# Output weights fetched in turn 30, bias rows in turn 36, three buffers of turned outputs, and the third projection in banks of its own

## The edit

Wo is put into the columns of `vt` that heads 0 to 5 have used up (the first 768 of each tile), with one layout for the host's array to fit, and is fetched in turn 30. The matmuls read it as two blocks of 256 columns. The bias rows b1 go where Wo was, four fetches in turn 36. The hidden tile moves to `stg`. There are three buffers of turned outputs; the second is fetched in turn 38 and the third in turn 39. The third projection writes banks 2 and 3, and VectorE evicts it before `z_norm(1)`. The store of the outputs of turn 36 is issued by ScalarE at the start of turn 38, not by SyncE in turn 37.

```diff
-        WO = [xT[:, h * 1024:(h + 1) * 1024] for h in range(8)]
-        OTL = [wts[:, 2048:3072], wts[:, 5120:6144]]
+        VT3 = vt[:].rearrange("p (t n) -> p t n", n=1024)
+        OTL = [wts[:, 2048:3072], xT[:, 9 * 1024:10 * 1024], wts[:, 5120:6144]]
...
-        HID, N2TM, JH = vt[:, 0:8192].bitcast(F32), vt[:, 8192:12288], vt[:, 16384:18432]
+        HID, N2TM, JH = stg[:, 0:4096], vt[:, 11 * 1024:15 * 1024], xT[:, 16 * 1024:18 * 1024]
...
+        def wo(h8, half):
+            t, off = divmod((2 * h8 + half) * 512, 768)
+            if off == 512:
+                return vt[:, t * 1024 + 512:t * 1024 + 1536].rearrange("p (b n) -> p b n", n=512)[:, :, 0:256]
+            return vt[:, t * 1024 + off:t * 1024 + off + 512].rearrange("p (b n) -> p b n", n=256)
...
-        B1B, B2 = stg[:, 0:4096], stg[:, 4096:5120]
+        B1B, B2 = xT[:, 0:8192].bitcast(F32), stg[:, 4096:5120]
...  SyncE, turn 38 and 39
                     load_o(0)
+                    sp.wait_ge(gate_mm, NU - 2)
+                    sp.wait_ge(key_mm, NU - 2)
+                    sp.wait_ge(qry_mm, NQ - 2)
+                    load_o(1)
-                if u >= 1 and has_q(u - 1):
+                if u >= 1 and has_q(u - 1) and u - 1 != NU - NSG:
                     store_o(u - 1)
...
                     sp.wait_ge(qry_mm, NQ)
-                    load_o(1)
+                    load_o(2)
...
             def refill(t):
-                sp.wait_ge(a_mm, t - 1)
-                load_o(t)
+                if t + 1 < PT:
+                    sp.wait_ge(a_mm, t - 1)
+                    load_o(t + 1)
                 sp.wait_ge(a_sq, t - 1)
                 load_x(t)
...  GpSimd's queue
-                if u == NU - UH:
...
-                    pool.dma_start(out=xT[:, 0:6144].rearrange("p (h n) -> p h n", h=6),
-                                   in_=dwo[0:768, :].rearrange("(h p) n -> p h n", p=128)).then_inc(ld_wo, 16)
+                if u == 6 * UH:
+                    pool.wait_ge(val_rk, 6 * UH)
+                    pool.dma_start(out=VT3[:, 0:10, 0:768], in_=dwo[:, 0:7680].rearrange("p (t n) -> p t n", n=768)
+                                   ).then_inc(ld_wo, 16)
+                    pool.dma_start(out=VT3[:, 10, 0:512], in_=dwo[:, 7680:8192]).then_inc(ld_wo, 16)
                 if u == NU - UH + 1:
...
-                    pool.dma_start(out=xT[:, 6144:8192].rearrange("p (h n) -> p h n", h=2),
-                                   in_=dwo[768:1024, :].rearrange("(h p) n -> p h n", p=128)).then_inc(ld_wo, 16)
+                    for k in range(4):
+                        pool.dma_start(out=B1B[:, k * 1024:(k + 1) * 1024], in_=db1[:, k * 1024:(k + 1) * 1024]
+                                       ).then_inc(ld_b1[k], 16)
...  TensorE
             def out_proj(t):
-                pe.wait_ge(ld_o[t % 2], 16 * (t // 2 + 1))
-                if t >= 2:
+                pe.wait_ge(ld_o[t % 3], 16 * (t // 3 + 1))
+                if t >= 3:
                     pe.wait_ge(a_ev, 2 * t)
+                first = (0, 4, 2)[t] if t < 3 else 4
...  ffn1
                 if 8 * t + s >= 4:
                     pe.wait_ge(f_ev1, 8 * t + s - 3)
+                elif s == 2:
+                    pe.wait_ge(a_ev, 6)
...
             out_proj(1)
-            out_proj(2)
-            pe.wait_ge(a_ev, 2)
             pe.wait_ge(nrm_cl, NU + 1)
             pe.wait_ge(qry_sq, NQ)
             pe.wait_ge(qry_dec, NQ)
+            out_proj(2)
+            pe.wait_ge(a_ev, 2)
...  ScalarE, at the head of a turn
+                if u == NU - 2:
+                    m = qn(NU - NSG)
+                    act.wait_ge(o_ev, m + 1)
+                    act.dma_start(out=od[:, 0:4, (H8 - 1) * 128:H8 * 128],
+                                  in_=OST[m % 2].rearrange("p (t n) -> p t n", n=128)).then_inc(st_o[m % 2], 16)
...  VectorE
             z_norm(0)
             z_var(1)
+            z_evict(2)
             z_norm(1)
...
-                if t + 3 < PT:
+                if 3 <= t + 3 < PT:
                     z_evict(t + 3)
```

More of the change, by code:

```diff
@@ L35, in build_program @@
     dwv = nc.dram_tensor("wv", [128, H8 * D], F32, kind="ExternalInput").ap()
-    dwo = nc.dram_tensor("wo", [H8 * 128, D], F32, kind="ExternalInput").ap()
+    dwo = nc.dram_tensor("wo", [128, H8 * D], F32, kind="ExternalInput").ap()
     dw1t = nc.dram_tensor("w1t", [D, FF], F32, kind="ExternalInput").ap()
@@ L80, in build_program @@
         ld_b1 = [sem(f"ld_b1{i}") for i in range(4)]
-        ld_o = [sem("ld_o0"), sem("ld_o1")]
+        ld_o = [sem("ld_o0"), sem("ld_o1"), sem("ld_o2")]
         ld_xt = [sem("ld_xt0"), sem("ld_xt1")]
@@ L151, in build_program @@
         WVf = tern[:, 49152:65536].bitcast(BF16)
-        WO = [xT[:, h * 1024:(h + 1) * 1024] for h in range(8)]
-        OTL = [wts[:, 2048:3072], wts[:, 5120:6144]]
+        VT3 = vt[:].rearrange("p (t n) -> p t n", n=1024)
+        OTL = [wts[:, 2048:3072], xT[:, 9 * 1024:10 * 1024], wts[:, 5120:6144]]
         N1T = [xT[:, k * 1024:(k + 1) * 1024] for k in (10, 11)]
         N1S, JO = [xT[:, k * 1024:(k + 1) * 1024] for k in (12, 13)]
-        HID, N2TM, JH = vt[:, 0:8192].bitcast(F32), vt[:, 8192:12288], vt[:, 16384:18432]
-        N2F = [[vt[:, 12288 + k * 1024:12288 + (k + 1) * 1024] for k in range(4)],
+        HID, N2TM, JH = stg[:, 0:4096], vt[:, 11 * 1024:15 * 1024], xT[:, 16 * 1024:18 * 1024]
+        N2F = [[vt[:, 15 * 1024:16 * 1024], vt[:, 16 * 1024:17 * 1024], vt[:, 17 * 1024:18 * 1024], xT[:, 8 * 1024:9 * 1024]],
                [xT[:, 14 * 1024:15 * 1024], xT[:, 15 * 1024:16 * 1024], below[:, 0:1024], below[:, 1024:2048]]]
+        def wo(h8, half):
[3 more added lines that the diff above has]
+            return vt[:, t * 1024 + off:t * 1024 + off + 512].rearrange("p (b n) -> p b n", n=256)
         XT = [wts[:, 0:2048].bitcast(F32), wts[:, 3072:5120].bitcast(F32)]
@@ L307, in load_o @@
                 sp.wait_ge(st_o[m % 2], 16 * (m // 2 + 1))
-                sp.dma_start_transpose(out=OTL[t % 2].rearrange("p (h n) -> p h n", h=8),
-                                       in_=d_o[t * 128:(t + 1) * 128, :]).then_inc(ld_o[t % 2], 16)
+                sp.dma_start_transpose(out=OTL[t % 3].rearrange("p (h n) -> p h n", h=8),
+                                       in_=d_o[t * 128:(t + 1) * 128, :]).then_inc(ld_o[t % 3], 16)
             def load_x(t):
@@ L485, in _ @@
                     load_w(h + 2)
-                if u == NU - UH:
-                    pool.wait_ge(gate_mm, u + 2)
-                    pool.wait_ge(key_mm, u + 2)
-                    pool.wait_ge(qry_mm, qn(u + 1) + 1)
-                    pool.dma_start(out=xT[:, 0:6144].rearrange("p (h n) -> p h n", h=6),
-                                   in_=dwo[0:768, :].rearrange("(h p) n -> p h n", p=128)).then_inc(ld_wo, 16)
+                if u == 6 * UH:
[3 more added lines that the diff above has]
+                    pool.dma_start(out=VT3[:, 10, 0:512], in_=dwo[:, 7680:8192]).then_inc(ld_wo, 16)
                 if u == NU - UH + 1:
@@ L495, in _ @@
                     pool.wait_ge(qry_mm, qn(u + 1) + 1)
-                    pool.dma_start(out=xT[:, 6144:8192].rearrange("p (h n) -> p h n", h=2),
-                                   in_=dwo[768:1024, :].rearrange("(h p) n -> p h n", p=128)).then_inc(ld_wo, 16)
[L499 to L504, removed]
+                    for k in range(4):
+                        pool.dma_start(out=B1B[:, k * 1024:(k + 1) * 1024], in_=db1[:, k * 1024:(k + 1) * 1024]
+                                       ).then_inc(ld_b1[k], 16)
+            pool.wait_ge(t_ok, ORDER_L[max(j for j in range(4, len(ORDER_L), 6))][1] + 1)
             pool.dma_start(out=B2, in_=db2[:]).then_inc(ld_b2, 16)
@@ L629, in out_proj @@
             def out_proj(t):
-                pe.wait_ge(ld_o[t % 2], 16 * (t // 2 + 1))
-                if t >= 2:
+                pe.wait_ge(ld_o[t % 3], 16 * (t // 3 + 1))
+                if t >= 3:
                     pe.wait_ge(a_ev, 2 * t)
+                first = (0, 4, 2)[t] if t < 3 else 4
                 for half in range(2):
                     for h8 in range(8):
-                        mm = pe.matmul(ps[(4 if t else 0) + half][:, 0:512], OTL[t % 2][:, h8 * 128:(h8 + 1) * 128],
-                                       WO[h8][:, half * 512:half * 512 + 512], start=(h8 == 0), stop=(h8 == 7))
+                        mm = pe.matmul(ps[first + half][:, 0:512].rearrange("p (b n) -> p b n", n=256),
+                                       OTL[t % 3][:, h8 * 128:(h8 + 1) * 128], wo(h8, half),
+                                       start=(h8 == 0), stop=(h8 == 7))
                 mm.then_inc(a_mm)
@@ L838, in _ @@
                     rnorm(0)
+            od = d_o.rearrange("(t p) n -> p t n", p=128)
             for u in range(NU):
                 jobs = tern_pieces(u)
+                if u == NU - 2:
[3 more added lines that the diff above has]
```

(6 more changed lines are left out.)

## What the kernel has to compute

```python
def step(S, qkva):                       # gated linear attention, 8 heads of 128
    q_t, k_t, v_t, a_t = qkva
    S = a_t[..., None] * S + k_t[..., None] * v_t[:, :, None, :]
    return (S, jnp.einsum('bhkv,bhk->bhv', S, q_t))
# q = l2norm(x @ Wq), k = l2norm(x @ Wk), v = x @ Wv, a = sigmoid(x @ Wg)
x = layernorm(x + o @ Wo)                # o: outputs of all heads, 1024 wide
h = act_quant(rmsnorm(x)) @ weight_quant(w1).T + b1      # 1024 -> 4096
h = gelu(h)
y = act_quant(rmsnorm(h)) @ weight_quant(w2).T + b2      # 4096 -> 1024
x = layernorm(x + y)
```

## Where the time went without the edit

| | |
|---|---|
| median of 3 runs | 920.74 us (919.75 to 924.87) |
| the profiled execution | 918.43 us; span of its slowest core 916.5 us |
| spans of the cores | 909.3 to 916.5 us |
| TensorE busy | 827.3 us, 90% of the span |
| VectorE, ScalarE, GpSimd busy | 671.6, 498.9, 183.1 us |
| `ffn1` matmuls (L680) | 228.3 us busy |
| `ffn2` matmuls (L689) | 111.8 + 56.6 + 56.6 us busy |
| `out_proj` matmuls (L635) | 63.5 us busy |

### Profiler output for the unedited kernel

One profiled execution on the slowest core, in us unless ns is written; L12 is line 12 of the kernel. 1 busy time (PEld: TensorE's weight loads), 2 busy tenths in 40 slices (PEclk: granted clock), 3 DMA queues, 4 the chain that ended last, 5 costly groups with the idle time before them and its releaser, 6 DMA issues.

```text
span 916.5 us, 16651 instructions; the slowest of 8 cores (909.3 to 916.5 us)
## 1 busy us (share of the span) xinstructions
PE 827.3 (90%) x4692; PEld 393.9 (43%) x4692; DVE 671.6 (73%) x1327; ACT 498.9 (54%) x838; POOL 183.1 (20%) x234
## 2 busy tenths in 40 slices
PE   2999888888888888679899999999999999999996
PEld 0444444445444443324344444444444444444442
DVE  0016788778798787757887887788788878787872
ACT  0335868898868888525534453445344443534341
POOL 3000444544444433521110111011001101110100
PEclk9999999999999999879899999999999999999999
DMA  9998874668954577992433343424351525033322
GB/s 136 171 243 280 272 206 131 141 133 264 271 167 107 103 250 203 214 226 54 92 70 93 70 93 81 104 54 107 70 116 46 116 69 107 21 81 70 72 48 77
DMA packets 144616, 119.76 MB, mean 131 GB/s; under 512 B 121360, under 2 KB 121488, under 8 KB 143760
## 3 DMA queue, kind: packets, MB, share of 16 engines
q1 hardware_dynamic: 138288, 100.88, 42.1%
q0 software_dynamic: 6240, 17.83, 11.7%
HBM read 96.14 MB, written 12.58 MB: 119 GB/s over the span
## 4 chain that ended last, share of the span: by engine, by line
PE 70%; ACT 8%; issue 8%; DVE 7%; DMA 5%; DVEq 1%; ACTq 0%; POOL 0%; SPq 0%; POOLq 0%
PE pt L689 24%; PE ps L680 24%; PE ps L635 6%; PE ps L523 4%; PE pt L523 4%; PE ps L535 3%; PE ps L545 2%; DVE work L1008 2%; PE ps L556 2%; DMA tern<-wv 2%; DMA od<-work 1%; ACT stg L825 1%; DMA wts<-od 1%; ACT work L789 1%; ACT work L759 1%
## 5 line engine op out<-in xcount | busy, mean ns | idle before, releaser
L680 PE MATMUL ps<-tern,xT 128*128 128x512 fp8e4 x1024 | 228.3, 383 | 3.8 <-DVE vt L1155 3.8
L680 PEld LDWEIGHTS ps<-tern,xT 128*128 128x128 bf16 x1024 | 100.7, 98 | 127.0 <-issue 7.9
L509 POOL TENSOR_TENSOR work<-work,stg 128x1024 f32<-128x1024 f32 x16 | 37.6, 2352 | 422.0 <-DVE xT L1133 422.0
L1155 DVE SCALAR_TENSOR_TENSOR vt<-ps,scp,stg 128x512 f32<-128x512 f32 x128 | 92.7, 747 | 39.5 <-PE ps L680 39.3
L689 PE MATMUL pt<-tern,vt 128*128 128x512 fp8e4 x512 | 111.8, 379 | 0.0
L878 ACT ACTIVATE vt<-vt 128x1024 f32<-128x1024 f32 x64 | 67.5, 1056 | 46.0 <-DVE vt L1155 45.8
L956 DVE TENSOR_TENSOR_SCAN work<-below,work 128x520 f32<-128x520 f32 (+1 forms) x40 | 45.3, 1132 | 44.9 <-ACT work L747 38.2
L1161 DVE TENSOR_REDUCE sct<-vt 128x1 f32<-128x1024 f32 x64 | 77.6, 1215 | 0.2 <-ACT vt L878 0.2
L689 PEld LDWEIGHTS pt<-tern,vt 128*128 128x128 bf16 x512 | 50.0, 98 | 60.5
L535 PE MATMUL ps<-xT,wts 128*128 128x512 bf16 (+1 forms) x320 | 73.5, 375 | 0.0
L635 PE MATMUL ps<-xT,wts 128*128 128x512 bf16 x256 | 63.5, 405 | 8.1 <-DMA wts<-od 8.0
(11 more groups left out here) (132 smaller groups left out, 1328.5 us busy)
## 6 DMA issues: line engine op xcount, KB each, us to landing
stg<-w2t SPq DMA_DIRECT2D x48, 512.0 KB, 5.1
stg<-w1t SPq DMA_DIRECT2D x32, 512.0 KB, 8.4
tern<-w1t SPq DMA_DIRECT2D x16, 512.0 KB, 16.8
wts<-xtm SPq DMA_DIRECT2D x16, 512.0 KB, 3.7
xT<-xdm POOLq DMA_DIRECT2D x4, 1024.0 KB, 34.0
od<-work SPq DMA_DIRECT2D x32, 128.0 KB, 4.8
tern<-w2t SPq DMA_DIRECT2D x8, 512.0 KB, 12.4
out<-work SPq DMA_DIRECT2D x8, 512.0 KB, 3.0
```

Of the source, the lines that this page charges most:

```text
L680: mm = pe.matmul(ps[s % 4][:, 0:512], N1T[t % 2][:, c * 128:(c + 1) * 128], tern[:, c * 4096 + s * 512:c * 4096 + (s + 1) * 512], start=(c ...
L1155: v.scalar_tensor_tensor(HID[:, s * 512:(s + 1) * 512], ps[s % 4][:, 0:512], scp[:, 4 + t:5 + t], B1B[:, s * 512:(s + 1) * 512], ALU.mult, ...
```

## Forecast, written ahead of the run

TensorE is almost never idle in the feed-forward stage, so the passage from attention's turns to the first feed-forward tiles decides; 1.5 + 2.5 = 4.0 us, plus about 1, gives 5 us: 915.5 us, range 909.5 to 921.

## Timing with the edit

The kernel now needs 0.53% more time.

The changed kernel took 925.92 us (median; lowest 924.51) against 920.61 us of the kernel before in the same rounds: ratio 1.0053, 95% interval 1.0038 to 1.0069. The forecast was 915.5 us.

What follows compares the result with a forecast made beforehand.

Steps and rivals of the forecast that it cites:

- the third projection leave the path: Passage to the feed-forward: three buffers take the 6.19 us hole before the third projection off the path, though not all comes back.
- the wait for the turned rows: Before the first feed-forward tile: quantized rows finish at 406.05 us and turning takes 3.4 us, so it starts near 409.6.
- The prediction's last term: Last turns and passage: about 1 us, an estimate, for fewer DMA stalls and a clock that falls less in shorter gaps.
- its way to a loss: Turns 30 and 36: weights and bias rows collide with the weight stream, holding up turns and late store; slower: 0.10.
- Its price for a loss: Collision with the weight stream: half of the store's 13.17 us would eat the gain and end at 922 us.
- The earlier first feed-forward tile: End of the passage: the tile starts near 409.6 us instead of 412.39, 2.8 us earlier; 2.5 us counted in the sum.
- the wait for VectorE behind the tile: Third hole of the passage, 3.82 us: stays about as long, while its end moves some 2.5 us earlier.
- The store on ScalarE's queue: Before the first projection, 1.81 us late: store starts later, lands about as early or earlier; 0 to 1.8 us, say 1.5.

## Afterwards

### Why the prediction was wrong

The kernel was forecast 5 us faster and came out 5.3 us slower (925.92 against 920.61 us). **The main cause is that the change moved idle time and transfers instead of removing them. The first feed-forward tile came after 6.5 us of idle time and began at TensorE's lower clock, and the feed-forward part grew by 3.0 us (2.8 us of the kernel's time came back when the gap was filled with matmuls of no use). The output weights fetched in turn 30 collided with the stream of w2: 5.9 us lost there, 2.7 us gained where the weights had been, net 3.2 us in the traces.** Another 1 us went between turn 38 and the first projection, and the passage from the first projection to the first feed-forward matmul gave back 2.2 us. The loss from the clock is shown as a price by a run. For the weights a run shows which turns they make long; the net 3.2 us is read from the traces of the two kernels and not confirmed as a price, as the second point tells.

1. **The idle time was moved, not removed, and TensorE came out of it at half clock.** The prediction let the third projection leave the path, kept the wait for the turned rows (right) and let all of the earlier start reach the end, with the feed-forward tile as quick as before (wrong). In the kernel before, the third projection ran at a granted clock of 0.52, took 6.52 us, and the clock was at 1.00 when the feed-forward tile began. Afterwards TensorE stood idle for 6.53 us and did the tile's first matmuls at the lower level: 23.73 us for 96 instead of 20.88 on the slowest core, and 22.23 to 23.73 instead of 20.88 over the eight. With 24 matmuls of no use in that gap they took 20.88 again on every core, and the kernel fell from ratio 1.0053 to 1.0023, by 2.8 us. The prediction's last term, about 1 us for fewer stalls and a clock that falls less, had the sign of the clock's part wrong. The Trainium skill, page "TensorE: Matmul & The Clock Gate", Part 1, says that the lower level is the default and that activity is what releases it; this case's rows agree (0.66 over the idle 6.5 us, 0.88 over the tile, 1.00 over the tile with the gap filled).

2. **The output weights in turn 30 collide with the stream of w2.** The weights, 4 MB as they are read, were 28.3 us in landing; the pieces of w2 and a store of outputs (17.49 us to land) came late, ScalarE and VectorE waited for them, and turns 31 to 34 (from VectorE's score mask of turn 31 to that of turn 34) took 31.69 us instead of 25.80. Where the weights had been before, turns 34 to 38 gained only 2.7 us. With only the weights moved to turn 35 in the changed kernel, turns 31 to 34 went back to 26.14 us, and with the bias rows late as well to 25.85. But the kernel didn't get its time back: the ratios were 1.0063 and 1.0043, against 1.0053 with the weights in turn 30, since turn 38 to 39 took 12.56 us beside the bias rows (7.98 in the changed kernel), and with the bias rows late it took 9.57 and the passage 23.23. The prediction had this collision as its way to a loss, with no term for it in the sum: the stretch into which the transfer went was not read. From 317 to 343 us, which is about that stretch, the DMA engines had been busy 0.80 of the time in the kernel before, at 241 GB/s; with the weights there the share was 1.05, at 239 GB/s. Its price for a loss, half of one store's 13.17 us, is 6.6 us where the stretch lost 5.9, but it was not worked out from this stretch, so that it came near is luck; net of the gain behind it the traces have 3.2.

3. **The earlier first feed-forward tile was right in size.** 2.8 us were forecast from first projection to first feed-forward matmul; it came to 2.16 us on the mean of the cores, and to 2.8 from the slowest core before to the slowest after (20.21 us, against 23.0 = 412.23 less 389.25). The core that was read had the longest passage of the eight (20.6 to 23.0 us). That the wait for VectorE behind the tile stays as long was right too: 3.81 us against 3.82.

4. **The store on ScalarE's queue didn't help.** The prediction gave it 0 to 1.8 us, and 1.5 in the sum, as it should land about as early or earlier. It was issued at 381.44 us instead of 371.63, still took 10.01 us, and the wait of the first projection grew from 1.81 to 4.36 us. The Trainium skill, page "DMA: Bandwidth & Descriptors", section "Issuing engines are not separate DMA queues", says that transfers started by different engines run on the same 16 DMA engines and interleave; the 10 us of 128 KB alone in ScalarE's queue, beside 2 MB of bias rows and the stream, agree. With the store put back on SyncE, the stretch from turn 38 to the first projection was 1.6 us shorter in the trace, and the time no different (1.0051 against 1.0053); put back beside the 24 matmuls, 0.6 us shorter and the time 0.26% lower. No run shows the 1.5 us as a gain, and the size of the loss isn't settled.

5. **The 1 us for fewer stalls in the last turns** was there, 2.07 us in turn 37 to 38 (part of the 2.7 us above), but 0.69 and 0.36 us went in the next two stretches.

With the store back on SyncE and the 24 matmuls in the gap, and the weights still in turn 30, the kernel was level with the one before (0.9997, 0.9983 to 1.0010), with turns 31 to 34 still at 31.80 us: the collision's net loss is then about paid by what the passage gives. With the weights in turn 35, the bias rows late and the store on SyncE, and buffers, banks, layout and order as changed, it was 0.25% slower: the bias rows, asked for late, made the third buffer's fetch take 20.7 us, so the gain of the passage hangs on the early bias rows. Whether layout or order also cost something there stays open.

### What to carry to other kernels

A transfer that is fetched earlier doesn't leave the DMA engines, it goes to another stretch: read the DMA share, the waits for the stream and the small stores of the stretch it goes to before counting what it leaves. A stretch that goes back to its old length is not yet time gained: look where the transfer went instead (here from turns 31 to 34 to turn 38 to 39). When work is taken out from between two waits of TensorE, ask what the gap left behind does to the clock of the work that follows; here the projection at the lower clock had run just before the clock came back, and some matmuls of no use in the gap can be worth their place (2.8 us here). A small store with two buffers behind it, queued after large loads, is on the path as soon as the loads are slow.

### What the runs showed of the hardware that was not expected

- A DMA transpose can keep SyncE's sequencer long: 10.01 us for one issue at 399.56 us in the run with all three transfers put back, soon after the bias rows were asked for, and 7.5 us at most with weights and bias rows late; 1.25 us is usual, and with the bias rows early no such issue took over 2.5 us. The next entry of the queue was issued at 409.67 us.
- A store of 128 KB took 17.49 us to land beside the weights and the stream, with a median of 4.9 us.
- With the weights beside the stream the DMA engines' busy share rose from 0.80 to 1.05 and the rate stayed (241 and 239 GB/s).
- With 24 matmuls in the gap (5.34 us, then 1.36 us idle) the granted clock was 1.00 through the gap and the tile.
